# A perceiver, Mamba, MoE and attention network: the causal attention in another order, four of its weight tiles split by GpSimd, residuals added by VectorE, and the last two expert steps of both stages joined

**Trace summary.** The page is one execution under the profiler, slowest core; times in us unless marked ns, Lnnn a source line. Parts: engine busy times, 40 slices in busy tenths (PEclk is TensorE's granted clock), DMA queues, the critical chain, the costliest instruction groups (busy, mean ns, idle before and its releaser), DMA issues.

```text
span 650.1 us, 9750 instructions
## 1 busy us (share of the span) xinstructions
PE 633.1 (97%) x3378; PEld 523.0 (80%) x3378; DVE 531.2 (82%) x748; ACT 433.4 (67%) x562; POOL 18.9 (3%) x30
## 2 busy tenths in 40 slices
PE   8889999999999999999999998999999999999997
PEld 7878999998876788888888887886775788888885
DVE  5856666665688899999999997987756899999996
ACT  5745544546584888888888876555446687778773
POOL 2000000003500000000000000000000000000000
PEclk9999999999999999999999999999999999999999
DMA  8922222201932799999999998636643799999990
GB/s 305 382 102 81 81 81 81 79 7 41 383 145 115 266 362 350 352 357 356 354 350 356 362 352 315 224 105 238 217 157 130 253 343 360 374 351 376 359 352 25
DMA packets 26085, 160.52 MB, mean 247 GB/s; under 512 B 3024, under 2 KB 3280, under 8 KB 10064
## 3 DMA queue, kind: packets, MB, share of 16 engines
q1 hardware_dynamic: 26064, 160.24, 66.5%
HBM read 159.97 MB, written 0.26 MB: 246 GB/s over the span
## 4 chain that ended last, share of the span: by engine, by line
PE 80%; DVE 9%; ACT 4%; issue 3%; DMA 3%; DVEq 0%; SPq 0%; ACTq 0%
PE PS L424 22%; PE PS L426 22%; PE PS L425 21%; PE PS L838 4%; DVE ring_low L1305 3%; DMA qk_sb<-in_qk 3%; PE PS L741 2%; PE PS L497 2%; PE PS L445 2%; ACT high L937 1%; PE PS L689 1%; PE PS L890 1%; ACT qkh L970 1%; PE PS L636 1%; DVE qkl L1305 0%
## 5 line engine op out<-in xcount | busy, mean ns | idle before, releaser
L1305 DVE TENSOR_TENSOR ring_low<-ring,high 128x2048 fp32r<-128x2048 f32 (+1 forms) x142 | 286.6, 2020 | 3.8 <-ACT high L937 3.7
L937 ACT CAST high<-ring 128x2048 fp32r<-128x2048 f32 (+1 forms) x140 | 238.3, 1708 | 6.2 <-PE PS L426 6.2
L424 PE MATMUL PS<-high,nTl 128*128 128x512 f32 x316 | 131.1, 415 | 1.3 <-DVE ring_low L1305 1.1
L426 PE MATMUL PS<-ring_low,nTh 128*128 128x512 f32 x316 | 123.9, 392 | 0.0
L425 PE MATMUL PS<-high,nTh 128*128 128x512 f32 x316 | 123.6, 391 | 0.0
L424 PE MATMUL PS<-high,hTl 128*128 128x512 f32 x188 | 73.4, 390 | 1.9 <-DVE hTl L1305 1.9
L426 PE MATMUL PS<-ring_low,hTh 128*128 128x512 f32 x188 | 73.4, 390 | 0.0
L425 PE MATMUL PS<-high,hTh 128*128 128x512 f32 x188 | 73.1, 389 | 0.0
L424 PEld LDWEIGHTS PS<-high,nTl 128*128 128x128 f32 x316 | 59.4, 188 | 13.2 <-issue 1.7
L426 PEld LDWEIGHTS PS<-ring_low,nTh 128*128 128x128 f32 x316 | 59.3, 188 | 13.2
L425 PEld LDWEIGHTS PS<-high,nTh 128*128 128x128 f32 x316 | 59.6, 189 | 11.2 <-issue 0.7
(11 more groups left out here) (279 smaller groups left out, 1040.1 us busy)
## 6 DMA issues: line engine op xcount, KB each, us to landing
ring<-in_w SPq DMA_DIRECT2D x64, 1024.0 KB, 4.8
ring<-in_gu SPq DMA_DIRECT2D x33, 1024.0 KB, 7.1
ring<-in_dn SPq DMA_DIRECT2D x33, 512.0 KB, 7.0
ring<-in_wq SPq DMA_DIRECT2D x8, 1024.0 KB, 4.8
ring<-in_wo SPq DMA_DIRECT2D x8, 1024.0 KB, 4.8
vo_sb<-in_vo SPq DMA_DIRECT2D x8, 640.0 KB, 3.9
qk_sb<-in_qk SPq DMA_DIRECT2D x7, 640.0 KB, 3.9
ring<-in_in_w SPq DMA_DIRECT2D x4, 1024.0 KB, 14.7
```

Source lines behind the costliest of these rows:

```text
L424: mm(dst, sl, mh, start=start, stop=False, **kw)
L426: return mm(dst, sh, ml, start=False, stop=stop, **kw)
L937: nc.scalar.copy(high[:, c % HIGHS, 0:n], ring[:, c % SLOTS, 0:n]).then_inc(hi_ready, 1)
L1305: return V.tensor_tensor(dst, src, hi.bitcast(F32), ALU.subtract)
```

**Old kernel.**

| | before |
|---|---|
| median of three executions | 652.86 us (651.35 to 653.61) |
| profiled execution | 651.84 us, span 650.1 us |
| PE busy | 633.1 us (97%) |
| DVE busy | 531.2 us (82%) |
| ACT busy | 433.4 us (67%) |
| POOL busy | 18.9 us (3%) |
| HBM read | 159.97 MB, 246 GB/s over the span |
| chain that ended last | PE 80%, DVE 9%, ACT 4%, issue 3%, DMA 3% |

**Computes.**

```python
def moe(x, gate_w, w1, w2):                      # second block, FF 2048, 8 experts
    ...
    h = silu(jnp.einsum('td,efd->tef', xf, w1))
    eo = jnp.einsum('tef,edf->ted', h, w2)
    out = jnp.einsum('ted,te->td', eo, combine)
...
# third block: H = 512, NH = 32, KVH = 4, HD = 128, E = 32, TOPK = 8, I = 256
resid = hidden_states
h = _rmsnorm(hidden_states, ln1_w)
q = (h @ Wq).reshape(B, S, NH, HD)
k = (h @ Wk).reshape(B, S, KVH, HD)
v = (h @ Wv).reshape(B, S, KVH, HD)
q = _rope(q, pos); k = _rope(k, pos)
...
scores = jnp.einsum('bqhd,bkhd->bhqk', q, k) / jnp.sqrt(jnp.float32(HD))
scores = jnp.where(causal[None, None], scores, jnp.float32(-1000000000.0))
attn = jax.nn.softmax(scores, axis=-1)
o = jnp.einsum('bhqk,bkhd->bqhd', attn, v).reshape(B, S, NH * HD) @ Wo
x = resid + o
resid = x
h = _rmsnorm(x, ln2_w)
...                                              # router: 8 of 32 experts, weights wfull
act = jax.nn.silu(g) * u
moe = jnp.einsum('tei,te,eih->th', act, wfull, Wd)
shared = jax.nn.silu(t @ Wsg) * (t @ Wsu) @ Wsd
return resid + (moe + shared).reshape(B, S, H)

x = x + _L0_xattn_ref(_layernorm(x, axis=-1), ...)
x = x + _L0_attn_ref(_layernorm(x, axis=-1), ...)
x = x + _L0_ffn_ref(_layernorm(x, axis=-1), ...)
```

**Patch.**

- The stream carries the tiles of attention as keys, query units 0 and 1, values, query unit 2 and on; before, keys and values came first.
- GpSimd makes the low parts of four tiles (keys, values, query units 2 and 3) and of half of the tile of query unit 0, in pieces of 128x512. VectorE made them before.
- TensorE, ScalarE and VectorE go through attention in another order; four calls of `keep_warm` in it (12, 8, 5 and 12) are gone. The output copy `aoT` has two buffers.
- The products with the identity that added the residuals are gone. VectorE adds the first residual after attention, and the second at the end of the kernel; GpSimd sums `xt` and `mid` for it.
- At the end of both expert stages the last two second products stand behind one another, after all transposes; each takes the high parts first and the low parts behind them.

```diff
...
+V_CHUNK = C_ATT + 3
+
+
 def wq_chunk(u):
-    return up_chunk(C_ATT + 2, u, A_LAG)
+
+    return C_ATT + 1 + u if u < 2 else up_chunk(C_ATT + 2, u, A_LAG)
 
...
+
+
+POOLED = {0: 2, 2: 4, 3: 5}
+
+
+def low_count(c):
+
+
+    pooled = (C_ATT, V_CHUNK, wq_chunk(2), wq_chunk(3))
+    return split_count(c) - sum(r < c for r in pooled)
...
-            aoT = sb("aoT", [P, 4, T], scope=scope)
+            aoT = sb("aoT", [P, 2, 4, T], scope=scope)
...
+            stream += [(C_ATT, wkv[0]), (wq_chunk(0), wq[0]), (wq_chunk(1), wq[1]), (V_CHUNK, wkv[1])]
+            for s in range(2, UNITS + A_LAG):
...
+
+            def chunk_low(c, pieces):
+
+                pool.wait_ge(hi_ready, split_count(c))
+                for q in pieces:
+                    part = slice(q * 512, (q + 1) * 512)
+                    i = nc.gpsimd.tensor_tensor(ring_low[:, c % SLOTS, part], ring[:, c % SLOTS, part],
+                                                high[:, c % HIGHS, part].bitcast(F32), ALU.subtract)
+                i.then_inc(lo_pooled, 1)
+
+            chunk_low(C_ATT, range(4))
+            pool.wait_ge(nT_ready, 16)
+            chunk_low(wq_chunk(0), range(2, 4))
+            chunk_low(V_CHUNK, range(4))
+            chunk_low(wq_chunk(2), range(4))
+            chunk_low(wq_chunk(3), range(4))
+
+            pool.wait_ge(mid_ready, 4)
+            pool.wait_ge(xt_ready, 2)
+            nc.gpsimd.tensor_tensor(res[:], xt[:], mid[:], ALU.add).then_inc(sum_ready, 1)
...
-            with pe.Fori(1, E1) as e:
+            with pe.Fori(1, E1 - 1) as e:
                 for t in range(4):
                     moe_step(e * 4 + t, 4 + t, e - 1)
+            for s in range(STEPS1 - 4, STEPS1 - 1):
+                moe_step(s, s)
+            up((STEPS1 - 1) % 2, up_chunk(C_W1, STEPS1 - 1), 0)
+            turn(STEPS1 - 2, STEPS1 % 2)
+            down(STEPS1 - 3, (STEPS1 - 1) % 2, down_chunk(C_W1, STEPS1 - 3, STEPS1), 0)
             turn(STEPS1 - 1, (STEPS1 - 1) % 2)
-            down(STEPS1 - 2, STEPS1 % 2, down_chunk(C_W1, STEPS1 - 2, STEPS1), 0)
-            pe.wait_ge(hT_ready, STEPS1)
-            down_last((STEPS1 - 1) % 2, down_chunk(C_W1, STEPS1 - 1, STEPS1), 4)
+            for s in (STEPS1 - 2, STEPS1 - 1):
+                pe.wait_ge(hT_ready, s + 1)
+                down_last(s % 2, down_chunk(C_W1, s, STEPS1), 4)
 
 
 
             keep_warm(10, PS[:, 1, :])
             to_features(PS[:, 7, :], nrm, norm_ready, 3)
             keep_warm(6, PS[:, 1, :])
-            for n in range(2):
-                pe.wait_ge(lo_ready, split_count(C_ATT + n))
+
+            def a_project(bank, c, first=False):
+
                 for k in range(KD):
-                    if n == 0 and k % 2 == 0:
+                    if first and k % 2 == 0:
                         pe.wait_ge(nT_ready, 14 + k)
-                    i = mm3(PS[:, 4 + n, :], nT_(k), chunk_part(C_ATT + n, k * 512, (k + 1) * 512),
-                            start=(k == 0), stop=(k == KD - 1))
+                    i = mm3(PS[:, bank, :], nT_(k), chunk_part(c, k * 512, (k + 1) * 512), start=(k == 0), stop=(k == KD - 1))
                 i.then_inc(ring_used, 1)
 
-            pe.wait_ge(mid_ready, 3)
-            pe.wait_ge(xt_ready, 2)
-            mm(ACC, ident[:], res[:], start=True, stop=False, skip_group_check=True)
-
             def a_q(u):
-                c0 = wq_chunk(u)
                 if u >= 2:
-                    pe.wait_ge(A["ropes"], u)
-                if u == 3:
-                    keep_warm(5, PS[:, 2, :])
-                pe.wait_ge(lo_ready, split_count(c0))
-                for k in range(KD):
-                    i = mm3(PS[:, 1 + u % 2, :], nT_(k), chunk_part(c0, k * 512, (k + 1) * 512),
-                            start=(k == 0), stop=(k == KD - 1))
-                i.then_inc(ring_used, 1)
+                    pe.wait_ge(A["ropes"], u - 1)
+                if u in POOLED:
+                    pe.wait_ge(lo_pooled, POOLED[u])
+                if u not in (2, 3):
+                    pe.wait_ge(lo_ready, low_count(wq_chunk(u)))
+                a_project(1 + u % 2, wq_chunk(u))
...
-                if u < 2:
+                if u == 1:
                     pe.wait_ge(LO["v"], 1)
...
-            def a_out(u):
+            def a_out(u, pieces=range(4)):
                 c0 = wo_chunk(u)
                 wait_chunk(pe, c0 % SLOTS, c0 // SLOTS)
                 pe.wait_ge(A["os"], u + 1)
-                for c in range(4):
-                    i = mm(ACC, aoT[:, c, :], ring[:, c0 % SLOTS, c * D:(c + 1) * D], start=False,
+                if u == 0:
+                    pe.wait_ge(xt_ready, 2)
+                for c in pieces:
+                    i = mm(ACC, aoT[:, u % 2, c, :], ring[:, c0 % SLOTS, c * D:(c + 1) * D], start=(u == 0 and c == 0),
                            stop=(u == UNITS - 1 and c == 3), skip_group_check=True)
-                i.then_inc(ring_used, 1)
...
+                if pieces[-1] == 3:
+                    i.then_inc(ring_used, 1)
+
+            pe.wait_ge(lo_pooled, 1)
+            a_project(4, C_ATT, first=True)
+            a_q(0)
+            a_q(1)
+            a_kT()
+            a_qT(0)
+            pe.wait_ge(lo_pooled, 3)
+            a_project(5, V_CHUNK)
+            a_scores(0)
+            a_qT(1)
+            a_q(2)
+            a_scores(1)
+            a_probT(0)
+            a_q(3)
+            a_value(0)
+            a_qT(2)
+            a_scores(2)
+            a_probT(1)
+            a_out(0)
+            a_value(1)
+            for s in range(4, UNITS - 1):
+                a_qT(s - 1)
+                a_q(s)
+                a_scores(s - 1)
+                a_probT(s - 2)
+                a_out(s - 3)
+                a_value(s - 2)
+            a_qT(UNITS - 2)
+            a_q(UNITS - 1)
+            a_scores(UNITS - 2)
+            a_probT(UNITS - 3)
+            a_qT(UNITS - 1)
+            a_value(UNITS - 3)
+            a_scores(UNITS - 1)
+            a_out(UNITS - 4)
+            a_probT(UNITS - 2)
+            a_out(UNITS - 3)
+            a_value(UNITS - 2)
+            a_probT(UNITS - 1)
+            a_out(UNITS - 2, range(0, 2))
+            a_value(UNITS - 1)
+            a_out(UNITS - 2, range(2, 4))
+            a_out(UNITS - 1)
 
...
-            mm(ACC, ident[:], xt[:], start=True, stop=False, skip_group_check=True)
-            mm(ACC, ident[:], mid[:], start=False, stop=False, skip_group_check=True)
...
-            with pe.Fori(0, (STEPS2 - 5) // 4) as i:
+            with pe.Fori(0, (STEPS2 - 5) // 4 - 1) as i:
                 for t in range(4):
                     ffn_step(i * 4 + 5 + t, 5 + t, i)
+            for s in range(STEPS2 - 4, STEPS2 - 1):
+                ffn_step(s, s)
+            ffn_up(STEPS2 - 1, STEPS2 - 1)
+            ffn_turn(STEPS2 - 1, STEPS2 - 1)
+            ffn_down(STEPS2 - 1, STEPS2 - 1)
             ffn_turn(STEPS2, STEPS2)
-            ffn_down(STEPS2, STEPS2)
-            pe.wait_ge(aT_ready, STEPS2)
-            down_last((STEPS2 - 1) % 2, down_chunk(C_FFN, STEPS2 - 1, STEPS2), 2)
+            for s in (STEPS2 - 2, STEPS2 - 1):
+                pe.wait_ge(aT_ready, s + 1)
+                down_last(s % 2, down_chunk(C_FFN, s, STEPS2), 2)
...
+                if t >= 1:
+                    chunk_high(down_chunk(C_W1, t, STEPS1), i)
                 if t == STEPS1 - 1:
                     hidden_T_high(s, t % 2)
-                if t >= 1:
...
+                nc.scalar.copy(aoT[:, u % 2].rearrange("p h t -> p (h t)"), PS[:, 7, :]).then_inc(A["os"], 1)
+
+            def ffn_high(n):
+                chunk_high(C_FFN + n, free=wq_chunk(UNITS - 1) + 1)
+
+            act.wait_ge(A["kT"], 1)
+            nc.scalar.copy(akTh[:].rearrange("p g t -> p (g t)"), PS[:, 6, :]).then_inc(H["kT"], 1)
+            a_copy_T(0)
+            chunk_high(wq_chunk(4))
+            act.wait_ge(ring_used, V_CHUNK + 1)
+            act.wait_ge(rstd_ready, 6)
+            act_fn(avh[:].rearrange("p g d -> p (g d)"), PS[:, 5, :], ACT.Copy, scale=rs[:, 1:2]).then_inc(H["v"], 1)
+            a_copy_T(1)
+            a_exp(0)
+            a_copy_pT(0)
+            a_exp(1)
+            a_copy_T(2)
+            a_copy_o(0)
+            chunk_high(wq_chunk(5))
+            a_copy_pT(1)
+            a_exp(2)
+            for s in range(4, UNITS - 1):
+                a_copy_T(s - 1)
...
-                if 2 <= s < UNITS + 2:
-                    a_copy_pT(s - 2)
...
+            a_copy_T(UNITS - 2)
+            a_copy_o(UNITS - 4)
+            ffn_high(0)
+            a_copy_pT(UNITS - 3)
+            a_copy_T(UNITS - 1)
+            a_exp(UNITS - 2)
+            a_copy_o(UNITS - 3)
+            a_exp(UNITS - 1)
+            a_copy_pT(UNITS - 2)
+            ffn_high(1)
+            a_copy_o(UNITS - 2)
+            a_copy_pT(UNITS - 1)
+            ffn_high(2)
+            a_copy_o(UNITS - 1)
+            ffn_high(3)
             root(6, rs[:, 2:3], ms[:, 0:1], bias=epsc[:, 1:2])
```

(148 more changed lines are left out.)

1 line of the change is left out of this document (removed).

**Outcome.** About level: a run takes 0.44% less time than it did.

The changed kernel takes 650.04 us (median of seven, 647.72 to 651.16) against 652.86 us before: a ratio of 0.9956, with a 95% interval of 0.9941 to 0.9971. It is faster by 2.8 us (0.4%), where 11.5 us were forecast, and lies outside the forecast range.

The account below looks back on a forecast made before the run. TensorE was taken to set the time from the first stage's last expert steps to the end. Savings of near 14 us at best against 2.5 us of new waits: 652.9 - 14 + 2.5 gives about 641.4 us, range 637.0 to 646.5.

Parts of the forecast that it names:

- The filler as time to be won: In attention, identity passes of 2.84, 1.95, 1.28 and about 2.84 us, together 8.9 us, give way to other units' work.
- the 2 us of idle time: In attention, some 2 us of the 0.77 us wait and the smaller gaps are filled.
- new waits, of late tiles mainly: In attention, waits for GpSimd's tiles, just in time, and VectorE's tight chain before the first scores: 2.5 us charged.
- mutual slowing: GpSimd and VectorE both split; four tiles come 3 to 4 us late, TensorE waits: about 656 us, slower at 0.04.
- The 18 pieces: GpSimd's 128x512 pieces cost 1.31 us each, 23.6 us in all; the last tile is ready near 425 or 426 us.
- The stage ends: At the two expert stage ends, joined steps fill most of the 1.05 and 0.84 us of idle time.
- The residual products: The identity product starting the residual sum goes, about 0.9 us; its two followers after attention count 0.7 us.
- The clock: TensorE's clock stays full; only in the slower case, about 656 us, does it drop in gaps left without filler.

**Why the prediction was wrong.**

The main cause: in the new attention the gain of the order is used up by GpSimd's work beside VectorE. The changed kernel takes 650.04 us (0.9956 of before); without GpSimd's 14 pieces behind the first projection of attention it takes 644.67 us (0.9876), 5.2 us less by the ratios. When 14 subtractions of the same shape were put back whose results nobody in attention awaits, the time rose to 650.62 us (0.9970). Attention lasts 90.70 us before and after, and the gain of 2.8 us is no more than that of the joined expert steps: they alone, in the kernel before, gave a ratio of 0.9959 (0.9945 to 0.9973).

In the profiled executions attention takes 88.13 us without GpSimd's work and 92.71 with the unawaited work, 4.6 us apart at about the same loss to TensorE's clock. Against the changed kernel's 90.70 it is only 2.6 us, because the clock took about 3.4 us from attention in the execution without the work and 1.8 in that of the changed kernel (1 minus the granted clock, times the stretch: an estimate). So the profiles show the larger part of the 5.2 us, and the rest is a difference between executions that was not traced.

- **The filler as time to be won.** The prediction counted 8.9 us of identity products that useful work would replace. That step failed. With the four fillers removed and nothing else changed, the kernel took 653.21 us against 652.35: 6.3 us of new waits for VectorE's low parts came in their place, and a fall of TensorE's clock that cost about 3.4. The filler stood for the most part in waits. In the changed kernel 8.1 us of idle time stand in attention, so the 2 us of idle time that the prediction meant to fill there were not won either. A busy engine was taken for the one that sets the time, though this part of its work had no reader.
- **GpSimd and VectorE together.** The prediction charged 2.5 us for new waits, of late tiles mainly, and named mutual slowing as the way to a slower kernel, with four late tiles, at 4% and 656 us. This term failed too: it was 5.2 us by the ratios. The slowing was there in every trace with both at work, but its path was another: TensorE waited for GpSimd once, and with nobody waiting for GpSimd the time was lost all the same, through VectorE's chain. VectorE's sum of two SBUF tiles (`rq`, in the rotation) went from 0.69 to between 1.28 and 1.57 us, its products by a scalar from 0.35 and 0.48 to 1.35 and 1.37, its split of unit 1's tile from 2.28 to 3.38; these six instructions are 5.3 us longer together. A piece on GpSimd took 1.27 us at the least and up to 3.31. The 18 pieces were expected to take 23.6 us and took 27.0; the last was done at 429.2 us, not 425 or 426. The one wait of TensorE for GpSimd is 2.79 us, for the half tile of query unit 0.
- **What the order gives without that.** With GpSimd's work left out, 8.1 us were gained (0.9876 of 652.35 us) where 11.5 were forecast with it. Some 2.7 of them belong to the joined stage ends and 0.6 to the residual products, which leaves 4.8 for the new order (2.6 in the profiled execution, for the reason above). The missing 3.4 us are put down to the first point, which is argued and not shown: filler gave way to waits for VectorE's and ScalarE's chain in front of the scores, where TensorE still waits 1.97 us for the low part of the transposed queries (`aqTl`), and the clock stands at 0.50 to 0.69 between 430 and 438 us. How the 3.4 us divide between the two was not measured.

```profile
430.54 0.33 PE L457 MATMUL PS<-akTh,aqTl 128*128 128x128 f32 x1 [1.97 <-DVE aqTl L1396]
```

- **The stage ends.** Expected were most of 1.05 and 0.84 us. In the kernel before with only these steps joined, the first end took 1.82 us less and the second 0.87. The first is more than its wait, among other things because TensorE's wait for the normalised input behind it shrank from 0.81 to 0.24 us. This step held, and gave 0.8 us more than it was counted at.
- **The residual products.** The two behind attention were counted at 0.7 us; the stretch from attention to the first product of the next stage shrank from 3.97 to 3.36 us, 0.6. That held. The 0.9 us of the one at the start of attention can't be found in a stage that kept its length; what took their place was not measured by itself.
- **The clock.** The prediction had it fall only in its slower case. It fell to 0.60 and 0.54 of full between 438 and 442 us, after idle times of 0.95, 0.47 and 1.99 us, about half speed and so the level of 1.2 GHz. With identity products put back into these waits it stayed at 1.00, but attention became only 0.2 us shorter, as TensorE then waited for VectorE. The Trainium skill ("TensorE: Matmul & The Clock Gate", What's actually happening) says that idle time brings TensorE to the lower level; the trace agrees. But the longest idle time, 2.79 us at 410 to 413 us, had no fall behind it, while with the four fillers removed from the kernel before one of 2.36 us had (0.59 and 0.56 between 422 and 426 us).

The trace shows which instructions slow each other. VectorE's additions and subtractions with both inputs in SBUF and its scalar products from SBUF to SBUF are slowed while GpSimd works, but for the first split, which began before GpSimd's and kept its 1.22 us; `ra` and `rb`, which read one input from PSUM, keep their 0.69 and 0.41 us. The Trainium skill ("SBUF — State Buffer", Who interferes with whom) says that VectorE's instructions with two SBUF inputs, and `tensor_scalar` in a two-port mode, contend with GpSimd for a pair of ports that the two share, and that the one behind blocks until the other's instruction ends. The durations agree: `rq` is longer by 0.6 to 0.9 us, less than one piece of 1.27 us.

Left to VectorE, the same pieces are dearer still: 654.73 us against 651.70 us of before in that comparison, with 5.26 us of waiting for unit 3's tile, whose split stood behind other work of VectorE. GpSimd is thus the better of the two places as tried, but not a free one: in this stretch VectorE's chain sets the time, and both choices lengthen it. Other places for these splits in VectorE's order were not tried. Moving the pieces into a stretch in which VectorE isn't on the path was not tried.

**What to carry to other kernels.**

Before filler is booked as a gain, take it out alone: if the time stays, its length measures for the most part a wait, and the gain must come from what ends that wait. Look at the granted clock too, since a fall can hide what the removal won. Work given to GpSimd is priced by what VectorE runs beside it: count VectorE's instructions between SBUF tiles in the same stretch at the length that they have beside GpSimd, and ask whether VectorE's chain is what TensorE waits for. And split a change by stages of the trace: here the small part, the two joined stage ends, gave as much alone as the whole change, and attention, the large part, kept its length.

**What was not expected of the hardware.**

- VectorE and GpSimd slowed each other by a factor of two and more for single instructions: 0.69 to 1.59 us on the mean for `rq` beside GpSimd's unawaited stream, 1.27 to 3.31 us at most for a GpSimd piece.
- Three idle times of at most 1.99 us each, spread over 9 us, came before a fall of TensorE's clock to about half, and one of 2.79 us did not; about 5 us of filler in four places kept it at 1.00.
- Filler has a value that its absence shows: without it, attention in the old order took 92.43 us instead of 90.70, with the clock at 0.50 to 0.64 in two places.
